# Re-staging the six turns of the tokens (transpose, split, first product) in a two-layer vision tower on one core

**Profiler page.** The page is one execution under the profiler, slowest core; times in us unless marked ns, Lnnn a source line. Parts: engine busy times, 40 slices in busy tenths (PEclk is TensorE's granted clock), DMA queues, the critical chain, the costliest instruction groups (busy, mean ns, idle before and its releaser), DMA issues.

```text
span 428.6 us, 7727 instructions
## 1 busy us (share of the span) xinstructions
PE 410.3 (96%) x3083; PEld 337.0 (79%) x3083; DVE 238.0 (56%) x721; ACT 168.5 (39%) x272; POOL 48.9 (11%) x107
## 2 busy tenths in 40 slices
PE   8999998999889999999999999999999999999993
PEld 7978887687568677686647688998899899788783
DVE  1657665513368776778365665558558116567523
ACT  1236442623656546353422545335324501620610
POOL 7222011240100000000001400000000201204002
PEclk9999999999999999999999999999999989989998
DMA  8999400000299000000003994124401000000001
GB/s 206 253 219 238 81 3 2 2 0 3 61 268 252 2 1 2 2 0 2 2 0 88 289 243 138 43 88 128 129 19 38 2 0 2 2 2 2 0 2 37
DMA packets 28657, 30.53 MB, mean 71 GB/s; under 512 B 4867, under 2 KB 24073, under 8 KB 28622
## 3 DMA queue, kind: packets, MB, share of 16 engines
q1 hardware_dynamic: 28072, 29.82, 27.5%
q10 hardware_dynamic: 390, 0.22, 0.2%
q0 software_dynamic: 160, 0.01, 0.0%
HBM read 29.63 MB, written 0.39 MB: 70 GB/s over the span
## 4 chain that ended last, share of the span: by engine, by line
PE 84%; DVE 8%; ACT 3%; issue 2%; DMA 1%; POOL 1%; DVEq 0%; POOLq 0%
PE ps L1373 73%; PE ps L1377 8%; PE ps L1385 3%; DVE bn L896 1%; DMA front<-in_x 1%; DVE front L1042 1%; DVE front L1041 1%; ACT front L626 1%; POOL rstd L488 1%; DVE xn L911 1%; ACT front L719 1%; DVE mv L899 1%; DVE front L1035 1%; DVE wide L1245 0%; DVE tok L993 0%
## 5 line engine op out<-in xcount | busy, mean ns | idle before, releaser
L1373 PE MATMUL ps<-halves 128*128 128x512 f32 x330 | 79.9, 396 | 0.6 <-ACT front L671 0.6
L1373 PE MATMUL ps<-front 64*64 64x64 f32 (+3 forms) x912 | 71.8, 265 | 3.8 <-ACT front L725 1.4
L1373 PEld LDWEIGHTS ps<-front 64*64 64x64 f32 (+2 forms) x912 | 64.7, 166 | 12.6 <-issue 4.9
L1373 PE MATMUL ps<-wide,front 128*128 128x192 f32 x432 | 73.5, 331 | 0.0
L1373 PEld LDWEIGHTS ps<-wide,front 128*128 128x128 f32 x432 | 71.9, 193 | 1.1 <-issue 0.6
L1373 PEld LDWEIGHTS ps<-halves 128*128 128x128 f32 x330 | 61.0, 188 | 13.8 <-ACT front L671 1.0
L671 ACT ACTIVATE front<-ps,colc 128x512 f32<-128x512 f32 x60 | 40.2, 691 | 50.2 <-PE ps L1373 50.1
L1377 PE MATMUL ps<-ident,front 128*128 128x128 f32 (+1 forms) x192 | 28.7, 276 | 2.5 <-ACT front L719 1.7
L1385 PE MATMUL ps<-ident 128*128 128x128 f32 x214 | 27.9, 289 | 1.6 <-POOL ident L440 1.6
L1385 PEld LDWEIGHTS ps<-ident 128*128 128x128 f32 x214 | 26.7, 203 | 2.6 <-POOL ident L440 1.6
L1193 DVE SCALAR_TENSOR_TENSOR xn<-ps,small,xn 128x192 f32<-128x192 f32 x28 | 9.7, 410 | 31.8 <-PE ps L1373 31.8
(11 more groups left out here) (259 smaller groups left out, 529.3 us busy)
## 6 DMA issues: line engine op xcount, KB each, us to landing
wide<-in_w SPq DMA_DIRECT2D x8, 576.0 KB, 4.5
wide<-in_w SPq DMA_DIRECT2D x8, 384.0 KB, 5.9
wide<-in_w SPq DMA_DIRECT2D x16, 192.0 KB, 6.3
front<-in_a2w SPq DMA_DIRECT2D x5, 576.0 KB
front<-in_a1w SPq DMA_DIRECT2D x5, 384.0 KB
front<-in_x SPq DMA_DIRECT2D x3, 512.0 KB, 7.3
front<-in_w_qkv SPq DMA_DIRECT2D x2, 576.0 KB, 7.0
front<-in_a1w SPq DMA_DIRECT2D x5, 192.0 KB
```

The source lines that it names most:

```text
L1373: return pe.matmul(o, l, r, start=start, stop=stop)
```

**Starting point.**

- median of 3 runs: 430.73 us (430.67 to 430.99)
- the profiled execution's own time, and its span: 430.32 us, 428.6 us
- TensorE matmul busy: 410.3 us (96%)
- VectorE, ScalarE, GpSimd busy: 238.0, 168.5, 48.9 us
- granted TensorE clock, mean: 0.988
- chain that ended last: PE 84%, DVE 8%, ACT 3%, issue 2%

**Reference program.**

```python
t = patches(x) @ w_patch + b_patch
t = attention0(layernorm(t, g1, beta1)) @ w_out + b_out + t      # 12 heads of 64
h = t + gelu(layernorm(t, g2, beta2) @ w_ff1) @ w_ff2            # width 768
h = LN(h + silu(f @ w_gate.T) * (f @ w_up.T))   # f: 4 experts, sliding-window attention, 12 heads of 16
h = LN(h + experts(h))                          # 8 experts, top 2 of softmax(h @ gate_w), gelu, width 768
h = LN(h + LN(decayed_attention(h) * sigmoid(h @ Wg1 @ Wg2) @ Wo))
h = LN(h + concat(class_experts(h[:, :6]), gelu(h[:, 6:] @ W1 + b1) @ W2 + b2))
```

**Patch.** The tokens are turned in parts, two tiles at a time in four of the turns (first, fourth, fifth, sixth) and all at once in the second and third; within a part all transposes of the first 128 columns come first, with a semaphore of their own, and ScalarE makes the high part first. The first products run on 256 columns of one half of the tokens (`half_product`, `up_high`, `up_rest`), while the other half is turned. Weight splits move (the feed-forward's ahead of the end of the first attention, the last layer's from ScalarE to VectorE, behind the fifth turn), the transposes of the last expert's weights move from the feed-forward to behind the third turn, and ScalarE's table loads and small exponentials are placed elsewhere. In the prologue of the windowed attention the first scores go ahead of the values, the decay exponentials leave for later steps, and VectorE takes one of the key masks. The number of filler matmuls falls from 107 to 73.

```diff
 WT_BANK = (2, 2, 0, 0)
+HT = T // 2
+TURNS = ((1, 0), (1, 1), (2, None), (3, None), (4, 0), (4, 1), (5, 0), (5, 1), (6, 0), (6, 1))
+
+
+def nth(n, g=None):
+
+    return TURNS.index((n, g)) + 1
+
+
+def parted(k):
+
...
+            def part_out(k, g, x, banks, norm=None, both_here=False):
+
+                def out_of(dst, c):
+                    src = ps[:, banks[c], 0:dst.shape[1]]
+                    if norm is None:
+                        return act.activation(dst, src, ACT.Copy)
+                    r = (R_LNA, R_LNB)[c] + norm
+                    return act.activation(dst, src, ACT.Identity, bias=col(r + 1), scale=col(r))
+
+                act.wait_ge(s["xA_mm"], k)
+                out_of(x.high[:, half(g)], 0).then_inc(s["part_hiA"], 1)
+                out_of(xT[:, 0, half(g)], 0).then_inc(s["xA_out"], 1)
+                if both_here:
+                    act.wait_ge(s["xB_mm"], k)
+                    out_of(xT[:, 1, half(g)], 1).then_inc(s["xB_out"], 1)
+                else:
+                    act.wait_ge(s["xB_out"], k)
+                out_of(x.both[:, half(g)], 1).then_inc(s["part_hi"], 1)
+
             heads_high(0)
 
...
+                    act.activation(woT[e][0:96, :, :], ps[0:96, at0 + 3, 0:2 * D].rearrange("p (a b) -> p a b", a=2),
+                                   ACT.Copy)
                 act.activation(wguT[e][:, 0, :], ps[:, at0 + 4, 0:2 * D], ACT.Copy).then_inc(s["wt_act"], 1)
...
+                else:
+                    act.wait_ge(s["ff_in"], 64)
+                    weights_high(wffx, wff1)
                 pT_out(hp)
                 if hp + 1 < PAIRS:
                     exp0(hp + 1)
                 if hp == 0:
                     heads_high(1)
-            act.wait_ge(s["ff_in"], 64)
-            weights_high(wffx, wff1)
             turned_weights(0)
-            tokens_out(2, xs0, 0, norm=2)
+            part_out(nth(2), None, xs0, (0, 1), norm=2)
             turned_weights(1)
 
             jobs = [0]
...
+            act.wait_ge(s["xA_mm"], nth(3))
+            act.activation(xT[:, 0, :], ps[:, 6, :], ACT.Copy).then_inc(s["xA_out"], 1)
             turned_weights(3)
-            act.wait_ge(s["xT_mm"], 3)
-            act.activation(xT[:, 0, :], ps[:, 6, :], ACT.Copy).then_inc(s["xT_act"], 1)
 
...
                 else:
-                    split_by(parity, qm[1][:, k], ps[:, 6, 0:4 * S])
+                    ins = split_by(parity, qm[1][:, k], ps[:, 6, 0:4 * S])
+                if x == 2 and e >= 1:
                     ins = split_by(pair, kb[1][:, k], ps[:, 6, 4 * S:8 * S])
                 ins.then_inc(s["qk1_done"], 1)
...
+            def fade_out(p):
+
+                if p == 0:
+                    act.wait_ge(s["dist_ready"], 2)
                 ins = act.activation(decay[:, p, :], dist[:, :], ACT.Exp, scale=slope[:, p:p + 1])
-            ins.then_inc(s["decay_exp"], 1)
+                if p == PAIRS - 1:
+                    ins.then_inc(s["decay_exp"], 1)
+
...
+                    fade_out(n - 4)
                 if e < EA - 1:
...
-
-            act.wait_ge(s["lg_sub"], 1)
-            act.activation(lg, lg, ACT.Exp).then_inc(s["lg_exp"], 1)
+            part_out(nth(4, 0), 0, xs, (7, 6), both_here=True)
+            part_out(nth(4, 1), 1, xs, (4, 5))
+            act.activation(spare[:, :], neghalf[:, 0:1], ACT.Gelu_apprx_tanh)
             for e in range(EM):
                 if e >= 2:
                     act.wait_ge(s["y_mm"], e - 1)
                 hidden(hT[:, e % 2], R_MOE + NF * e, ACT.Gelu_apprx_tanh)
+                if e == 0:
+                    act.wait_ge(s["lg_sub"], 1)
+                    act.activation(lg, lg, ACT.Exp).then_inc(s["lg_exp"], 1)
                 if e + 2 < EM:
                     w1_high(e + 2)
                 if e == EM - 2:
...
-            act.wait_ge(s["y_half"], 2)
-            weights_high(wm0x, m0w1)
-            tokens_out(5, xs, 0)
             act.wait_ge(s["zeros_made"], 2)
             for j in range(2):
+                part_out(nth(5, j), j, xs, ((6, 5), (7, 2))[j], both_here=j == 0)
...
-            tokens_out(6, xs, 0)
-
+            act.activation(spare[:, :], neghalf[:, 0:1], ACT.Gelu)
+            part_out(nth(6, 0), 0, xs, (6, 7), both_here=True)
+            part_out(nth(6, 1), 1, xs, (4, 5))
+
+            hidden(hT[:, 0], R_M0, ACT.Gelu, range(4))
+            for k in range(2):
+                act.wait_ge(s["hc_mm"], k + 1)
+                if k == 0:
+                    ins = act.activation(hc[:, 0:T], ps[:, 6, :], ACT.Gelu)
+                else:
+                    act.activation(hc[:, T:T + 2 * P], ps[:, 7, 0:2 * P], ACT.Gelu)
+                    ins = act.activation(hc[0:96, T + 2 * P:2 * T], ps[0:96, 7, 2 * P:4 * P], ACT.Gelu)
+                ins.then_inc(s["hc_done"], 1)
+            hidden(hT[:, 0], R_M0, ACT.Gelu, range(4, NF))
             act.wait_ge(s["cl_sub"], 1)
             act.activation(cls_l, cls_l, ACT.Exp).then_inc(s["cl_exp"], 1)
...
+            def part_low(k, g, x, bank=None, norm=None):
+
+                if bank is not None:
+                    dst, src = xT[:, 1, half(g)], ps[:, bank, 0:half(g).stop - half(g).start]
+                    dve.wait_ge(s["xB_mm"], k)
+                    if norm is None:
+                        ins = dve.tensor_copy(dst, src)
+                    else:
+                        ins = dve.tensor_scalar(dst, src, col(R_LNB + norm), col(R_LNB + norm + 1), ALU.mult, ALU.add)
+                    ins.then_inc(s["xB_out"], 1)
+                    dve.wait_ge(s["xB_out"], k)
+                dve.wait_ge(s["xA_out"], k)
+                dve.tensor_tensor(x.low[:, half(g)], xT[:, 0, half(g)], x.high[:, half(g)].bitcast(F32), ALU.subtract)
+                dve.wait_ge(s["part_hi"], parted(k))
+                dve.tensor_tensor(x.lowB[:, half(g)], xT[:, 1, half(g)], x.both[:, half(g)].bitcast(F32),
+                                  ALU.subtract).then_inc(s["part_lo"], 1)
+
+            def weights_split(w, raw_w):
+
+                k = w.high.shape[1]
+                dve.tensor_copy(w.high, raw_w[:, 0, 0:k])
...
             centre(of(tok), of(xn), 1)
-            heads_low(0)
-
...
+                    weights_low(wffx, wff1, 3)
                 out0(hp)
...
+            turned_first(0)
+            centre(of(tok), of(xn), 1)
+            turned_rest(0)
+            part_low(nth(2), None, xs0, 1, norm=2)
+            turned_weights(1)
             dve.wait_ge(s["bcast_in"], 6 * 16)
             for h in range(2):
                 r = slice(64 * h, 64 * h + 64)
                 ins = dve.tensor_copy(slope[r, :], slopes[r, :].rearrange("p (a h) -> p h a", h=2)[:, h])
...
-            dve.wait_ge(s["xT_mm"], 3)
-            dve.tensor_copy(xT[0:DB, 1, :], ps[0:DB, 7, :]).then_inc(s["xT_dve"], 1)
 
...
+            dve.wait_ge(s["qk1_mm"], 3)
+            for y in range(2):
+                ins = dve.tensor_scalar(kb[1][:, 0, :, y, :],
+                                        ps[:, 2, 4 * S:8 * S].rearrange("p (b j) -> p b j", j=S),
+                                        pair[:, y:y + 1], None, ALU.mult)
+            ins.then_inc(s["k1_first"], 1)
...
             gated(1)
             centre(of(tok), of(xn), 0)
+            added(1)
             moments(of(tok), 1)
+            part_low(nth(4, 0), 0, xs)
             centre(of(tok), of(xn), 1)
-            dve.wait_ge(s["xT_mm"], 4)
-            dve.tensor_copy(xT[:, 1, :], ps[:, 1, :]).then_inc(s["xT_dve"], 1)
-
-            tokens_low(xs, 3)
+            part_low(nth(4, 1), 1, xs, 5)
...
-            dve.tensor_copy(xT[:, 1, :], ps[:, 1, :]).then_inc(s["xT_dve"], 1)
-            tokens_low(xs, 4)
-            weights_low(wm0x, m0w1, 5)
+            part_low(nth(5, 1), 1, xs, 2)
             dve.wait_ge(s["gate1_mm"], 1)
             dve.tensor_copy(g1T[DB:DB + 16], ps[DB:DB + 16, 3, :]).then_inc(s["gate1_done"], 1)
+            dve.wait_ge(s["m0_in"], 64)
+            weights_split(wm0x, m0w1)
             dve.wait_ge(s["gate3_mm"], 1)
...
+            def turn_part(x, g, normed, banks):
+
...
+                    last = g is not None or pair[0] == 2
+                    for i in pair:
+                        pe.wait_ge(s["ln_done"], NT * (normed - 1) + i + 1)
+                        ins = tr(ps[:, banks[0], place(i)], x[:, i, 0:P])
+                    if last:
+                        ins.then_inc(s["xA_mm"], 1)
+                    for i in pair:
+                        for r in (slice(0, DB), slice(DB, P)):
+                            ins = mm(ps[r, banks[1], place(i)], x[:, i, P:D], ident[:, :], True, True)
+                    if last:
+                        ins.then_inc(s["xB_mm"], 1)
+
...
 
             keep_busy(9, 3)
-            turn_tokens(xn, 1, 1, twice=True)
-            keep_busy(6, 3)
-            xT_ready(1)
-
...
+            def high_half(o, w, n, x, g):
+
+                mm(o, w.high[:, n], x.high[:, half(g)], True, False)
```

(196 more changed lines are left out.)

161 lines of the change are left out of this document (78 added, 83 removed).

**After the run.** The kernel now needs 3.0% less time.

The changed kernel takes 417.94 us (median of 4 runs, 416.88 to 418.84) where the kernel before takes 430.86 us (430.67 to 431.6): a ratio of 0.9696, interval 0.9669 to 0.9724. The profiled execution of the changed kernel is the longest of its four, 418.84 us with a span of 417.0 us.

A forecast was written before the change was run, and what follows sets the result against it. TensorE sets the time nearly everywhere (96% busy, 84% of the chain). Gains 1.8 + 1.4 + 4.3 + 2.4 + 2.2 + 2.4 - 1.0 = 13.5 us, less 1 us for new waits, give 418.2 us, range 413.5 to 423.5.

The forecast's parts named there:

- Halving the tokens in four turns: First, fourth, fifth, sixth turns: useful products replace fillers and waits, saving 1.8, 2.4, 2.2 and 2.4 us.
- smaller matmuls: Halved turns: 256-column matmuls take half of 0.234 us, plus 1 us in all for weight loads.
- The feed-forward's split moved into slack: Second turn: low split on VectorE no longer stands ahead of the residual TensorE awaits for 1.23 us; about 1.4 us.
- The third turn: Weight transposes done while the copies run, and windowed-attention scores some 3 us sooner; 4.3 us in the sum.
- weight transposes done under the copies: Third turn: TensorE leaves the feed-forward 2.1 us of weight transposes earlier, doing them while the copies run; 1.3 us.
- earlier scores: Third turn: without ScalarE's decay exponentials and table load, and one mask on VectorE, scores come some 3 us sooner.
- A lower clock with fewer fillers: Whole kernel: could cost some 20 us and bring the time to 435 us; no separate chance given.
- New waits, 1 us: 1 us taken off the gain for a LayerNorm behind a split and a later expert choice.
- a LayerNorm that stands behind a split: VectorE: part of the second half's LayerNorm waits behind the first half's split; within the 1 us for new waits.
- an expert choice that starts later: Expert choice starts later behind a table load; within the 1 us for new waits.

**Why the prediction was right in its sum and wrong in its parts.**

The change was forecast to bring 12.5 us, and brought 12.9 us (430.86 to 417.94 us). The main cause of the measured outcome is TensorE's work around the turns, in two parts. The larger is that four turns work on halves of the tokens: with these made whole the kernel gave up 6.1 us of the gain (ratio to the kernel before 0.9838 instead of 0.9696). The other is the order of the transposes: with that put back as well it gave up 4.8 us more (0.9949). The remaining 2.2 us are the moved splits and the reordered prologue. (Each ratio is to the kernel before on the same chip, and is turned into time with its 430.9 us. The intervals leave some 1.6 us either way; with the time lost to the low clock estimated and taken out, the three parts are 7.9, 4.0 and 1.1 us.) In turn:

- **Halving the tokens in four turns: right in kind, near in size.** Forecast: 1.8, 2.4, 2.2 and 2.4 us, less 1 us for smaller matmuls, 7.8 us in all. Measured: 6.1 us by the times, 7.5 us by the traces: with whole turns the same stretches of TensorE's work were longer by 0.4, 3.0, 2.6 and 1.5 us. So the fourth and the fifth turn gave more than forecast, the first and the sixth less. The price of small matmuls was right: 20 matmuls of 256 columns and the start of what follows are 2.48 us apart (225.63 to 228.11 us in the changed kernel), 0.124 us each, against 0.234 us for 512 columns. Two halves cost 0.014 us more than the whole, 0.9 us for the 65 matmuls that were halved, where 1 us was taken.

- **The order of the transposes: the step that was left out.** The sum priced the grouping (the 128-column transposes of two tiles first, then four 64-column matmuls in a row) at nothing. It shortens the turning of two tiles from 1.46 us to 0.90 us. Alone, on the kernel before, it brought 3.7 us (ratio 0.9915); taken out of the changed kernel it cost 4.1 us (0.9792 against 0.9696). Where the time went can be read from the starts of single instructions where the granted clock is 1.00. Behind a transpose the next instruction starts after 0.109 us, be it another transpose or a matmul of 128 columns. Into a matmul of 64 columns it is 0.20 us, and out of one 0.20 us again. It makes no difference whether what follows is a transpose or another matmul; the end of the sixth turn of the kernel before shows both:

```profile
394.49 0.43 PE L1373 MATMUL ps<-ident,xn 128*64 128x128 f32 x2
394.85 0.44 PE L1377 MATMUL ps<-ident,xn 128*128 128x128 f32 x2
395.22 0.43 PE L1373 MATMUL ps<-ident,xn 128*64 128x128 f32 x2
395.58 2.05 PE L1385 MATMUL ps<-ident 128*128 128x128 f32 x16
```

  The 64-column matmul takes 0.36 us before a transpose (394.49 to 394.85) and 0.36 us before a filler, a matmul of 128 columns (395.22 to 395.58). And the third turn, which has only transposes, is fast:

```profile
104.06 1.09 PE L1377 MATMUL ps<-ident,tok 128*128 128x128 f32 x8 [0.65 <-DVE tok L993]
104.99 1.28 PE L1385 MATMUL ps<-ident 128*128 128x128 f32 x10
```

  Eight transposes, 128 and 64 columns wide in turn, take 0.93 us, 0.116 us each, and the fillers behind them, which are matmuls, start without delay (0.109 us). So neither the kind of instruction nor the width of a transpose costs, but the step between matmuls of 64 columns and the other instructions. In the sets of weights two transposes are 0.20 us apart as well where the rows fall from 128 to 64 (94.655 and 94.858 us in the kernel before). Such a step takes 0.20 us instead of 0.109, and the instruction behind it starts some 0.05 us late, 0.14 us in all.

  Turned one by one, two tiles have four such steps, grouped they have two: an estimated 0.3 of the 0.56 us. The rest is that the two 64-column matmuls of a tile, for the lower and the upper half of the partitions, now stand side by side and run at the same time (two start at 385.97 us, 6 ns apart). In a set of weight transposes, where nothing but the order changed, four steps fewer took it from 3.47 to 2.92 us (from 78.11 to 81.58 us in the kernel before, from 75.84 to 78.76 us in the changed kernel), 0.14 us each.

- **The feed-forward's split moved into slack: right.** Forecast 1.4 us. The stretch from the last attention step to the weight transposes shrank from 5.59 to 4.43 us, and the residual's wait of 1.23 us is gone. With halves and order undone the kernel still had this (4.42 us). The stretch lost 1.16 us, somewhat less than forecast.

- **The third turn: the step that failed.** Forecast 4.3 us (1.3 for weight transposes done under the copies, 3 for earlier scores). Measured between the turn's first projection and the end of the windowed attention: 119.51 us before, 119.60 us after. The 1.3 us never came, since the transposes moved behind the turn only to be waited for there: the projections start after a wait of 1.47 us for ScalarE's copies of them. (From the feed-forward's first product to there it is 24.09 us instead of 24.61, and with the order put back 24.66: what was gained is the order's. The set that moved takes 3.44 us in the kernel before, from 97.75 to 101.19 us, where the forecast took 2.1.) In that wait TensorE's granted clock fell (0.50 from 102.6 us on, 0.51 from 104 to 106 us), and the projections took 7.09 us instead of 5.59. Of the 3 us for earlier scores, half was real: in the kernel with halves and order undone, whose clock stayed high (granted 1.00 from 100 to 120 us), that stretch took 118.05 us, 1.5 us less. Its projections, behind the same wait:

```profile
104.95 5.55 PE L1467 MATMUL ps<-xT,turned 128*128 128x512 f32 x24 [1.47 <-ACT turned L656]
```

  That the rest was an error of reasoning is argued from the trace, not shown by a run. An earlier softmax helps only as far as TensorE stood idle for it, and in the kernel before it was busy for 13.89 us of the 16.6 between 103.4 and 120 us; two sets of values and a projection now stand ahead of its first use. With the wait taken away the changed kernel is 3.0 us faster to the end of that stage, and its clock stays high (granted 1.00 from 98 to 110 us). This is where the forecast gain of the third turn went.

- **A lower clock with fewer fillers: real, but small.** The author's estimate beforehand was that it could cost some 20 us and bring the time to 435 us (20 us on top of the forecast's 418.2 would be 438); no run shows such a cost. In the changed kernel the low clock behind the third turn (granted 0.50) ends by 106 us and costs 1.6 us: with the idle stretch filled, the same 24 matmuls took 5.48 instead of 7.09 us. The fall did not follow each such stretch: of four kernels with the same wait of 1.47 us, three have the low clock behind it (lowest 0.51 in the changed kernel, 0.55 with the order off, 0.50 with the halves off, in stretches of 2 us) and one does not (1.00 with both off). What decides it was not shown. The four executions of the changed kernel differ as well: two have a mean granted clock of 0.987 and spans of 417.0 and 416.6 us, two have 0.994 and 0.992 and spans of 415.0 and 415.1 us. In the profiled execution of the changed kernel none of the other turns shows a low clock (granted 1.00 from 106 to 338 us and from 342 to 400 us), though 34 of 107 fillers went. A low stretch among the eight experts (granted 0.52 from 338 to 340 us) is nothing new: the kernel before has one too (0.50 from 344 to 346 us).

- **New waits, 1 us: near.** The forecast named two, a LayerNorm that stands behind a split and an expert choice that starts later. The first did not show: in the fourth turn the second half's LayerNorm, now behind the first half's split on VectorE, still waited 0.60 us for GpSimd's root. The second did. ScalarE's exponential of the expert choice now stands between the first and the second expert with a table load on either side (1.28 us each), and TensorE waits 1.26 us for the activations behind it, where it had waited 0.58 us before. With halves and order undone this stage took 27.68 us instead of 26.90, 0.8 us more.

So it was luck that the total came out within 0.4 us of the forecast. Two errors cancel: some 4 us of the order not seen, and 4.3 us of the third turn not delivered.

**What to carry to other kernels.**

Price what an engine does by the distance between starts, and compare the same work in two places of one trace: eight transposes took 0.93 us in one turn, four transposes and two matmuls 1.46 us in another, and both were there to be read before any change. Then look at how many columns each of them has, and put those of one shape side by side (0.90 us for two tiles instead of 1.46). Count an earlier input as gain only up to the idle time that the waiting engine has in that stretch. When work is moved behind a point, look for who reads it next: the wait that moved along cost 3.0 us here, half of it by the clock that fell in it, where moving the work was to bring 1.3 us.

**What the runs showed of the hardware that was not expected.**

- On TensorE a step from transposes or matmuls of 128 columns to matmuls of 64 columns, or back, takes 0.20 us instead of 0.11, and delays the next by some 0.05 us; a step from transposes to matmuls of 128 columns takes no longer than one between two transposes (0.109 us). Two tiles turned one after the other, each by two transposes and a 64-column matmul, took 1.46 us; as two 128-column transposes and then four 64-column matmuls, also six calls, 0.90 us.
- Grouping took a set of weight transposes from 3.47 to 2.92 us (alone, on the kernel before, another set from 3.44 to 2.87 us), while a set with transposes only takes 2.25 us (93.45 to 95.70 us in the kernel before).
- Two 64-column matmuls for the two halves of the partitions, issued one behind the other, started 6 ns apart and ran at the same time (385.97 us in the changed kernel).
- An idle stretch of only 1.47 us, after a stretch of small transposes, went with a fall of the clock in three kernels of four (in the changed kernel granted 0.64 from 102 to 104 us, then 0.51 to 106 us; in the fourth 1.00 throughout).
- A call of a 128x128 matmul in f32 appears as two records; 13 calls took 3.0 us, 0.23 us each, so the 34 fillers that went stood for an estimated 7.8 us of TensorE's time, much of it now filled with products.
